# The down-projection of the experts, padded with zeros to 128 rows in both products

## What was changed

The tile of hidden features `h_ex` grows from 176 to 256 columns, and the columns behind 176 of both its buffers are set to zero once, before the first tile. The second transpose takes all 128 columns, and the second product takes all 128 rows; the copy on ScalarE (256 columns) was already this wide.

```diff
-        h_ex, at = carve(at, 2, FM), at + 2 * FM
+        h_ex, at = carve(at, 2, E), at + 2 * E
...
                 t, p = s_ex[:, j % 2, :], p_ex[:, j % 2, :]
+                if j == 0:
+                    link(dve.memset(h_ex[:, :, FM:E], 0.0))
...
-                dve.scalar_tensor_tensor(out=h_ex[:, j % 2, :], in0=p, scalar=unscale[:, 1, 1:2], in1=pQ[j % 2][:, FM:2 * FM],
+                dve.scalar_tensor_tensor(out=h_ex[:, j % 2, 0:FM], in0=p, scalar=unscale[:, 1, 1:2], in1=pQ[j % 2][:, FM:2 * FM],
...
-                pe.transpose(pO[0:F2, S:2 * S], h_ex[:, j % 2, P:FM], id32).then_inc(hT_full, 1)
+                pe.transpose(pO[:, S:2 * S], h_ex[:, j % 2, P:2 * P], id32).then_inc(hT_full, 1)
...
-                w = [wd_ex[0:n, bass.ds(experts[j], 1), i, :].rearrange("p e f -> p (e f)") for i, n in enumerate((P, F2))]
-                pe.matmul(pM[:, 0:E], hT[:, j % 2, 0, :], w[0], start=True, stop=False)
-                pe.matmul(pM[:, 0:E], hT[0:F2, j % 2, 1, :], w[1], start=False, stop=True).then_inc(M_full, 1)
+                w = wd_ex[:, bass.ds(experts[j], 1), :, :].rearrange("p e i f -> p (e i) f")
+                for i in range(2):
+                    last = pe.matmul(pM[:, 0:E], hT[:, j % 2, i, :], w[:, i, :], start=(i == 0), stop=(i == 1))
+                last.then_inc(M_full, 1)
```

More of the change, by code:

```diff
@@ L20 @@
 FE = NEX * FM
-F2 = FM - P
 CAP = B * S
```

## What the kernel has to compute

```python
h1 = jnp.einsum('nc,efc->enf', xf, expert_fc1)
h2 = jnp.einsum('nc,efc->enf', xf, expert_fc2)
h = jax.nn.silu(h1) * h2
out_e = jnp.einsum('enf,ecf->enc', h, expert_proj)
y = jnp.einsum('ne,enc->nc', combine, out_e)
```

## Baseline

| | |
|---|---|
| median of 3 runs | 263.81 us (261.67 to 265.52) |
| time of the profiled execution | 264.11 us |
| its span in the profile | 262.1 us |
| TensorE matmuls (PE) busy | 197.1 us, 75% |
| TensorE weight loads (PEld) busy | 144.8 us, 55% |
| VectorE (DVE) busy | 158.8 us, 61% |
| ScalarE (ACT) busy | 122.1 us, 47% |
| GpSimd (POOL) busy | 130.0 us, 50% |
| mean granted clock of TensorE | 0.935 |
| L1249 matmuls (128 deep), 46 | 14.4 us |
| L1250 matmuls (48 deep), 46 | 16.5 us |
| L1240 matmuls (48 columns), 23 | 6.3 us |

### Profiler output for the unedited kernel

One profiled execution on the slowest core, in us unless ns is written; L12 is line 12 of the kernel. 1 busy time (PEld: TensorE's weight loads), 2 busy tenths in 40 slices (PEclk: granted clock), 3 DMA queues, 4 the chain that ended last, 5 costly groups with the idle time before them and its releaser, 6 DMA issues.

```text
span 262.1 us, 4799 instructions
## 1 busy us (share of the span) xinstructions
PE 197.1 (75%) x1473; PEld 144.8 (55%) x1473; DVE 158.8 (61%) x444; ACT 122.1 (47%) x333; POOL 130.0 (50%) x155
## 2 busy tenths in 40 slices
PE   1999958650768459898779969887999999997200
PEld 0889946440555346676558748665566666664000
DVE  3785245482765999698778798881553444434034
ACT  1240493644468965956458444222554545442000
POOL 6798900473527529873885176240134334343253
PEclk9999999999999777999799999999999999999555
DMA  6949994999995202522020001023442322110095
GB/s 206 304 161 359 419 401 119 325 286 348 270 358 187 80 4 80 163 80 81 3 81 4 0 3 52 30 83 85 120 139 62 104 86 78 62 40 22 4 276 204
DMA packets 26601, 37.78 MB, mean 144 GB/s; under 512 B 2764, under 2 KB 19920, under 8 KB 26448
## 3 DMA queue, kind: packets, MB, share of 16 engines
q1 hardware_dynamic: 15584, 24.16, 27.8%
q10 hardware_dynamic: 9120, 9.10, 12.2%
q0 software_dynamic: 1872, 4.22, 4.7%
HBM read 23.55 MB, written 14.83 MB: 146 GB/s over the span
## 4 chain that ended last, share of the span: by engine, by line
PE 55%; DVE 17%; issue 8%; ACT 8%; DMA 7%; SPq 2%; POOL 1%; ACTq 0%; DVEq 0%; POOLq 0%
PE pQ L1228 8%; PE pM L1250 6%; PE pU L1187 6%; PE pD L1201 5%; PE pT L1063 5%; PE pQ L1105 5%; DVE Z L786 4%; PE pM L1249 4%; ACT Z L544 4%; PE pO L1121 3%; DVE ex L729 3%; PE pO L1239 2%; DMA Z<-ys 2%; PE pT L1210 2%; DMA x_sb<-x 1%
## 5 line engine op out<-in xcount | busy, mean ns | idle before, releaser
L461 POOL DMA_INDIRECT ys<-w_ex,kT x23 | 22.6, 983 | 49.6 <-DVE w_ex L964 49.6
L433 POOL TENSOR_TENSOR hst<-hst,half 128x16 f32<-128x16 f32 x8 | 24.2, 3027 | 36.8 <-DVE hst L805 36.8
L544 ACT ACTIVATE Z<-Z,a_tm 128x128 f32<-128x128 f32 x128 | 40.1, 389 | 3.6 <-POOL Z L426 3.6
L1187 PE MATMUL pU<-x2T,up 128*128 128x256 f16 x264 | 37.1, 295 | 5.6 <-DVE w_up L937 5.6
L1187 PEld LDWEIGHTS pU<-x2T,up 128*128 128x128 f16 x264 | 26.8, 105 | 13.2 <-DVE w_up L937 6.3
L964 DVE TENSOR_SCALAR w_ex<-pM,kT 128x256 f32<-128x256 f32 x23 | 11.1, 483 | 32.7 <-PE pM L1250 32.7
L1105 PE MATMUL pQ<-qk,kT 32*128 32x128 f32 x256 | 27.1, 372 | 3.6 <-DVE Z L786 3.6
L786 DVE SCALAR_TENSOR_TENSOR Z<-pQ,Z 128x512 f32<-128x512 f32 x32 | 20.6, 685 | 13.2 <-ACT Z L544 8.8
L1105 PEld LDWEIGHTS pQ<-qk,kT 32*128 32x128 f32 x256 | 23.0, 265 | 8.1 <-DVE Z L786 4.3
L1121 PE MATMUL pO<-Z,va 128*32 128x128 f32 x256 | 14.0, 353 | 16.9 <-DVE Z L786 16.9
L1201 PE MATMUL pD<-w_dn,w_up 128*128 128x256 f32 (+1 forms) x96 | 25.6, 392 | 1.2 <-DVE x_sb L945 1.2
(11 more groups left out here) (175 smaller groups left out, 382.5 us busy)
## 6 DMA issues: line engine op xcount, KB each, us to landing
xs<-pad ACTq DMA_DIRECT2D x5, 1677.0 KB, 15.9
Z<-m_rows SPq DMA_DIRECT2D x16, 512.0 KB, 4.6
kT<-xs SPq DMA_DIRECT2D x23, 129.0 KB, 2.1
w_ex<-up_ex SPq DMA_DIRECT2D x4, 704.0 KB, 11.5
wd_ex<-down_ex SPq DMA_DIRECT2D x1, 2048.0 KB, 17.7
Z<-ys SPq DMA_DIRECT2D x8, 256.0 KB, 5.0
x_sb<-x SPq DMA_DIRECT2D x8, 128.0 KB, 3.6
w_up<-up SPq DMA_DIRECT2D x2, 512.0 KB, 7.1
```

The lines of the kernel that those rows point to most:

```text
L433: link(pool.tensor_tensor(hst[:, r, 4, :], hst[:, r, 3, :], half[:, :], ALU.pow))
L461: pool.indirect_dma_start(out=ys[:, :], out_offset=bass.IndirectOffsetOnAxis(ap=to, axis=0), in_=y_ex[:, j % YR, :], in_offset=None, bound ...
L544: last = act.activation(Z[:, n % ZB, i, :], Z[:, n % ZB, i, :], ACT.Exp, bias=a_tm[:, h:h + 1], scale=-1.0)
L1187: last = pe.matmul(pU[n % 2][:, w * TOK:(w + 1) * TOK], up16[:, c, a, w, kk, :], x2T[:, g % 2, part_x, kk, :], start=(kk == 0 and i == 0), ...
```

## Expected

TensorE was taken to bound the expert stage; 23 x (0.24 - 0.05) = 4.4 us saved, less perhaps 0.4 us for the first and last tiles, left 4.0 us, so 259.8 us was forecast, between 257.2 and 262.9 us.

## Timing with the edit

Faster: a run takes 3.0% less time than it did.

With the change the kernel takes 254.43 us (median of 4, 253.19 to 255.51). The kernel before, measured beside it, takes 262.74 us (median of 4, 261.39 to 265.52). The ratio is 0.970, with a 95% interval from 0.962 to 0.978: faster by 3%, 8.3 us.

What follows compares the result with a forecast made beforehand.

Steps and rivals of the forecast that it cites:

- What bound the stage: Expert stage: TensorE sets the pace, matmuls filling a 10 us window at full clock, other engines busy at most 5.12 us.
- the price of a changed depth: Down-projection: the 48-deep product's weight load idles 0.33 us, unhidden, on changing depth; removing this saves about 0.24 us a tile.
- the term for the second transpose: Expert tile: widening the second transpose from 48 to 128 columns gives back 0.05 us a tile (step 0.11 to 0.16 us).
- The pair of down-projection products: Expert tile: four matmuls of both products, all full depth at 0.23 us each, take 0.92 us instead of 1.16 us.
- The first and last tiles: Ends of the expert stage: these tiles wait for other engines, which takes perhaps 0.4 us off the gain.
- The single memset: VectorE at the stage's start: an estimated 0.2 us, counted as nothing because TensorE isn't yet saturated there.
- strongest way to end on the other side: Second product: gaps come from changed operands or data type, nothing is removed, 265.0 us; no separate chance given.

## Looking back

### Why the prediction was wrong

The main cause of the gain: TensorE hides a weight load behind the matmul ahead of it where both use 80 rows or more, both 48 or both 64, and does not where one of them uses 128 rows and the other 48 or 64. The 48-deep product stood between 128-deep ones, so each tile had two unhidden loads; without them it takes 2.20 us and not 2.54 us, 23 times. With the transpose widened alone and the product left at 48 rows the kernel took 262.83 us, against 262.58 us of the kernel before beside it; with the product made 128 deep alone it took 256.06 us and 2.20 us a tile, the pace of the whole change.

What bound the stage was read rightly. PE filled the window before and fills it after, no other engine came near, and all that a tile saved came off the end. The mechanism was right too: the load of the 48-deep product that started late, with its own matmul, was taken for the price of a changed depth, paid on entering and on leaving. Only its general form was too wide, as 80 or 96 rows behind 128 are a changed depth as well and cost nothing (2.20 us a tile). The forecast was 259.8 us (257.2 to 262.9) and the time is 254.43 us, because the sum held 0.19 us a tile (0.24 us saved on the products, 0.05 us lost on the transpose) where 0.35 us were saved. Two terms were off, and at the end of the stage the clock came on top:

- The step that failed is the term for the second transpose. It grew from 48 to 128 columns and was to give back 0.05 us a tile, as its step would grow from 0.11 us to the 0.16 us of the first one. The 0.16 us were no price of 128 columns. They were the second unhidden load at work: the first transpose came right behind the 48-deep product. With the products 128 deep both steps are 0.10 to 0.12 us, and with the second transpose put back to 48 columns its step is 0.11 us. With the transpose widened and the product left at 48 rows, both transposes are 128 wide and the steps are 0.16 and 0.11 us. So the width costs nothing, and the term is 0.05 us gained and not 0.05 us lost, an error of 0.10 us a tile or 2.3 us in all.
- The pair of down-projection products was to go from 1.16 us to 0.92 us and went to 0.86 us. The 0.92 us were four times 2.76/12 = 0.23 us, from a row of twelve such products in the shared expert. A busy time of overlapping records holds the tail of the last one. With one record of 0.38 us taken off, eleven steps are 2.38 us, 0.216 us each, and four of them 0.87 us, which is what was measured. This is 0.06 us a tile, 1.4 us in all.
- The first and last tiles were to take 0.4 us off the gain. In the profiled executions the last pair of products ran at half the clock before the change, which cost 0.99 us, and at full clock after it. Without these 0.99 us the stage gave 7.52 + 0.25 = 7.8 us, 0.3 us under 23 x 0.35 us, so the term itself was about right. Whether the clock fell there in the other executions, the medians' among them, isn't known.

The single memset, an estimated 0.2 us that was counted at nothing, took 0.192 us on VectorE at 177.3 us, before the first tile, and cost nothing that shows. With 0.35 us a tile the sum is 23 x 0.35 = 8.05 us, or 7.7 us with the 0.4 us taken off, beside 8.3 us measured between the medians. The rest lies within what the start of the stage varies: its first row transposes came between 176.27 and 182.08 us in the profiles of the eight kernels.

The prediction's strongest way to end on the other side, that the gaps come from the change of operands or data type and nothing is removed, did not happen: with the same operands and types, 48 and 64 rows in the second product kept the two idle times of 0.33 us, and 80, 96 and 128 rows removed them.

The page "TensorE: Matmul & The Clock Gate" of the Trainium skill says, in its section "The mechanism", that a weight load overlaps with running matmuls "only when row_grp differs", row_grp being the mask of the 32-row strips that an instruction uses. Taken by itself this is not what the traces show: loads of 128 rows ran ahead behind matmuls of 128 rows (the load at 204.01 us, its matmul at 204.22 us), and those that came at a change between 128 rows and 48 or 64 waited. The measurement decides. The same section of the Trainium skill also says that the load is pulled ahead when it targets the background weight buffer, which would fit the hidden loads, but no run here shows which buffer a load goes to. The same page of the Trainium skill, under "LDWEIGHTS (loading the stationary operand)", says that a load's time goes with its columns and not with its depth. The traces bear out that the depth hardly matters: the median load of 48 rows by 128 columns, in the kernel with both products 48 deep, is 186 ns and that of 128 by 128, after the change, 190 ns. The columns matter, but less than in proportion: 48 of them in place of 128 make 103 ns of 140 ns in the second transpose.

The page "TensorEngine Tiling (Array Packing)" of the Trainium skill lists, under "Available Configurations", splits of the array into row tiles of 64 and of 32 rows. The limit found here between 64 and 80 rows would fit a product of up to 64 rows being run as such a tile. This is a conjecture; the runs show the limit and not its reason, and not whether the 0.34 us a tile are the time of the two loads alone.

### What to carry to other kernels

Among 128-deep matmuls a float32 product of 48 or 64 rows wasn't cheaper for its depth, and it cost two weight loads that nothing hid, here 0.34 us for each visit. Where the operands can hold zeros at no cost, make it deeper than 64 rows (80 were enough here), or put the shallow products side by side, so that the depth changes once for all of them: with both products of a tile 48 deep the tile took the same 2.54 us as with one. Products of several tiles side by side were not tried. The shared expert of this kernel still has four groups of four 64-deep products, each 1.05 or 1.06 us to the next start where four 128-deep ones take 0.87 us; padding those was not tried either. In a profile, look at the weight loads and not at the matmuls: a load that starts together with its own matmul, behind an idle time for which nothing is to blame but "issue", is not hidden; and take the cost of pipelined matmuls from start to start.

### What the runs showed of the hardware that was not expected

- The limit: with 48 and with 64 rows in the second product a tile took 2.54 us, with 80, 96 and 128 rows 2.20 us, and none took a time between. The depths of 64, 80 and 96 were run once each.
- One unhidden load makes the next step longer as well. The first transpose behind the 48-deep product took 0.16 us to the next start, behind a deep one 0.11 to 0.12 us.
- A clock that falls early in the kernel need not cost anything. In the profiled execution after the change the mean granted clock was 0.801, against 0.935 before, since it stood at 0.50 from 30 to 90 us; yet the expert stage began 0.67 us earlier. Another execution of the same kernel with a mean of 0.944 took 255.51 us, the longest of the four. Of 13 executions of the kernel before, the three with a mean over 0.93 took 262.88 to 264.29 us and the ten with 0.80 to 0.83 took 259.58 to 266.24 us.
- Whether the clock falls at the last pair of products differed between the profiles. In the kernel before and in that with 64 rows it fell before or as the pair began, in that with the wide transpose alone during it; in the others, the one with both products 48 deep among them, the pair ran at full clock to its end. TensorE idled for 0.67 us ahead of that pair in all eight kernels. The three in which it fell are also those whose last pair started latest (at 241.50 to 241.77 us of the span, against 237.87 us or earlier). Why it fell in one and not in the others stays open.
